# Two accumulators in place of four replicas for the experts' scattered rows

## The diff under test

The tables have one half each. For a pair, TensorE copies the second expert's 48 token numbers to all partitions (`others`, a product with a constant matrix), VectorE compares them with the first expert's token of each partition (`compare`), which gives a 0/1 matrix `same`, and a product of `same` with the hidden rows brings the first expert's hidden row of a shared token to the second expert's slot. A third down product adds it, with the first expert's weights, to the second expert's result row. The first expert's row of such a token is scattered to a row behind the tokens that is not read. The destination indices are formed for each pair instead of for half a turn. After the layer two replicas are added instead of four; GpSimd has no part in that any more.

```diff
-        rep = take(4, SUB, D)
+        rep = take(2, SUB, D)
+        take(2, SUB, D)
...
-        rep_all = take(SEQS, 4, SUB, D)
+        rep_all = take(SEQS, 2, SUB, D)
...
-        spread = sb("spread", [E, P])
+        spread = key[:, CAP:CAP + P]
+        other = key[:, CAP + P:CAP + P + 2 * CAP].rearrange("e (a c) -> e a c", a=2)
+        same = sb("same", [SLOT, 2, CAP])
+        doubled = sb("doubled", [P, 2])
+        left = sb("left", [P, PAIRS])
+        to_trash = sb("to_trash", [P, PAIRS])
...
             for b in range(SEQS - 1):
                 for r in replicas:
-                    queue.dma_start(rep_all[:, b, r], run_rows(acc[1][r // 2], REP * (r % 2) + b * T, SUB))\
+                    queue.dma_start(rep_all[:, b, r], run_rows(acc[1][r], b * T, SUB))\
...
+                for r in range(2):
+                    sp.dma_start(rep[:, r], seq_rows(acc[0][r], b)).then_inc(rep_loaded[r], 16)
...
-                a, b = acc[layer]
-                sp.dma_start(a[N:, :].rearrange("(n p) d -> p n d", p=P),
-                             zero[:, None, :].to_broadcast([P, 2 * REP // P - N // P, D])).then_inc(S["zeroed"], 16)
-                sp.dma_start(b[N:, :].rearrange("(n p) d -> p n d", p=P),
-                             zero[:, None, :].to_broadcast([P, 2 * REP // P - N // P, D])).then_inc(S["zeroed"], 16)
+                for r in range(2):
+                    sp.dma_start(acc[layer][r][N:, :], zero[:]).then_inc(S["zeroed"], 16)
...
-                                            slot_out[0:USED, k, :], None, bounds_check=2 * REP - 1, oob_is_err=True,
+                                            slot_out[0:USED, k, :], None, bounds_check=REP - 1, oob_is_err=True,
...
-                        pool.wait_ge(S["ring_ready"], turn * 2 + (layer * TURNS * 2 + half + 1))
+                        if not last:
+                            pool.wait_ge(S["ring_ready"], turn * 2 + (layer * (TURNS - 1) * 2 + half + 1))
...
-            def combine(b):
-                pool.wait_ge(rep_loaded[2], b * 16)
-                pool.wait_ge(rep_loaded[3], b * 16)
-                pool.sem_inc(S["gated"], 1)
-                pool.tensor_tensor(rep[:, 2], rep[:, 2], rep[:, 3], ALU.add).then_inc(S["rep_half"], 1)
...
-                    act.activation(h2T[0:F, j % 2], bank[0:F, 4 + j % 2, 0:P], ACT.Copy).then_inc(S["h2T_slots"], 1)
+                    act.activation(h2T[0:F, j % 2], bank[0:F, 4 + j % 2, 0:P + CAP], ACT.Copy).then_inc(S["h2T_slots"], 1)
...
+                def others(turn, j, slot, n):
+
+                    pe.wait_ge(S["other_ready"], n)
+                    pe.matmul(bank[:, 4 + j % 2, P:P + CAP], mean_s[0:E, :], other[0:E, j % 2, :],
+                              start=True, stop=True).then_inc(S["other_done"], 1)
+
                 def hidden(turn, j, slot, n):
+                    pe.wait_ge(S["same_ready"], n)
                     pe.wait_ge(S["h2_ready"], n)
                     pe.sem_inc(S["gated"], 1)
-                    pe.transpose(bank[0:F, 4 + j % 2, 0:P], h2[:, j % 2, :], ident_s[:]).then_inc(S["ht_done"], 1)
+                    pe.transpose(bank[0:F, 4 + j % 2, 0:P], h2[:, j % 2, :], ident_s[:])
+                    pe.matmul(bank[0:F, 4 + j % 2, P:P + CAP], h2[0:SLOT, j % 2, :], same[:, j % 2, :],
+                              start=True, stop=True).then_inc(S["ht_done"], 1)

                 def down(turn, j, slot, n):
                     pe.wait_ge(S["h2T_slots"], n)
                     if not (isinstance(n, int) and n <= 2):
                         pe.wait_ge(S["out_ready"], n - 2)
                     wgu, wdn, loaded, count = weights(turn, j, slot)
-                    for e in range(2):
-                        last = pe.matmul(bank[e * SLOT:(e + 1) * SLOT, 6 + j % 2, 0:D],
-                                         h2T[0:F, j % 2, e * SLOT:(e + 1) * SLOT], wdn[:, e * D:(e + 1) * D],
-                                         start=True, stop=True)
-                    last.then_inc(S["down_done"], 1)
-
-                pair_steps(pe.Fori, layer, ((0, rows), (1, gate_up), (2, hidden), (3, down)))
+                    pe.matmul(bank[0:SLOT, 6 + j % 2, 0:D], h2T[0:F, j % 2, 0:SLOT], wdn[:, 0:D], start=True, stop=True)
+                    pe.matmul(bank[SLOT:USED, 6 + j % 2, 0:D], h2T[0:F, j % 2, SLOT:USED], wdn[:, D:2 * D],
+                              start=True, stop=False)
+                    pe.matmul(bank[SLOT:USED, 6 + j % 2, 0:D], h2T[0:F, j % 2, P:P + CAP], wdn[:, 0:D],
+                              start=False, stop=True).then_inc(S["down_done"], 1)
+
+                pair_steps(pe.Fori, layer, ((0, rows), (1, gate_up), (2, hidden), (3, down), (1, others)))
...
+                dve.memset(spread, 0.0)
+                after()
...
-                dve.scalar_tensor_tensor(out=dst_idx[:], in0=tokf[:], scalar=slots_s[:, 1:2], in1=empty[:],
-                                         op0=ALU.add, op1=ALU.add).then_inc(S["idx_ready"], 1)
+                dve.tensor_scalar(left[:], bank[:, TOK_BANK, 0:PAIRS], 1.0 / D, None, ALU.mult)
+                after()
+                dve.tensor_tensor(dst_row[:], tokf[:], empty[:], ALU.add)
+                after()
+                dve.tensor_scalar(to_trash[:], dst_row[:], -1.0, slots_s[:, 1:2], ALU.mult, ALU.add)\
+                   .then_inc(S["idx_ready"], 1)
...
-                    first, last = (isinstance(turn, int) and turn == t for t in (0, TURNS - 1))
                     for k in ks:
-                        if not first:
-                            dve.wait_ge(scattered[k], turn * 16 + 16 * layer * TURNS)
-                        if not last:
-                            dve.wait_ge(gathered[k], turn * 16 + 16 * (layer * TURNS + 1))
+                        dve.wait_ge(gathered[k], turn * 16 + 16 * (layer * TURNS + 1))
                     dve.sem_inc(S["gated"], 1)
-                    at = turn * RING + ks[0]
-                    done = dve.tensor_copy(dst_ring[:, ks[0]:ks[-1] + 1], dst_idx[:, bass.ds(at, len(ks))])
-                    if not last:
-                        done = dve.tensor_copy(src_ring[:, ks[0]:ks[-1] + 1], src_idx[:, bass.ds(at + RING, len(ks))])
-                    done.then_inc(S["ring_ready"], 1)
+                    dve.tensor_copy(src_ring[:, ks[0]:ks[-1] + 1], src_idx[:, bass.ds(turn * RING + (RING + ks[0]), len(ks))])\
+                       .then_inc(S["ring_ready"], 1)
+
+                def another(turn, j, slot, n):
+
+                    dve.tensor_scalar(other[0:E, j % 2, :], firsts[:], ident_s[0:E, bass.ds(turn * (2 * RING) + (2 * j + 1), 1)],
+                                      None, ALU.mult).then_inc(S["other_ready"], 1)
+
+                def compare(turn, j, slot, n):
+
+                    dve.wait_ge(S["other_done"], n)
+                    dve.sem_inc(S["gated"], 1)
+                    dve.tensor_scalar(same[:, j % 2, :], bank[0:SLOT, 4 + j % 2, P:P + CAP],
+                                      left[0:SLOT, bass.ds(turn * RING + j, 1)], None, ALU.is_equal)\
+                       .then_inc(S["same_ready"], 1)
+                    after()
+                    dve.tensor_reduce(doubled[0:SLOT, j % 2:j % 2 + 1], same[:, j % 2, :], AX.X, ALU.add)
...
-                    if j in (0, RING // 2):
+                    if j in (0, RING // 2) and not (isinstance(turn, int) and turn == TURNS - 1):
                         indices(turn, j // (RING // 2))
                     dve.wait_ge(S["down_done"], n)
                     if not (isinstance(turn, int) and turn + j // RING == 0):

                         dve.wait_ge(scattered[slot], turn * 16 + 16 * (layer * TURNS + j // RING))
                     dve.sem_inc(S["gated"], 1)
+                    pair = bass.ds(turn * RING + j, 1)
+                    after()
+                    dve.scalar_tensor_tensor(out=dst_ring[:, slot:slot + 1], in0=doubled[:, j % 2:j % 2 + 1],
+                                             scalar=to_trash[:, pair], in1=dst_row[:, pair], op0=ALU.mult, op1=ALU.add)
                     dve.tensor_copy(slot_out[:, slot, :], bank[:, 6 + j % 2, 0:D]).then_inc(S["out_ready"], 1)

-                pair_steps(dve.Fori, layer, ((1, hidden), (3, rows_out)))
+                pair_steps(dve.Fori, layer, ((1, hidden), (3, rows_out), (1, compare), (0, another)))
...
-                for r in range(1, 4):
-                    dve.wait_ge(loaded[r], count)
-                    dve.sem_inc(S["gated"], 1)
-                    last = dve.tensor_tensor(total if r == 3 else parts(0), parts(0), parts(r), ALU.add)
-                    if r < 3:
-                        after()
-                return last
+                dve.wait_ge(loaded[1], count)
+                dve.sem_inc(S["gated"], 1)
+                return dve.tensor_tensor(total, parts(0), parts(1), ALU.add)
...
+                dve.wait_ge(S["y2_ready"], b)
                 dve.sem_inc(S["gated"], 1)
```

(45 more changed lines are left out.)

## The program it belongs to

```python
# cut from the reference: x (tokens, 256), E = 64 experts, CAP = 48 slots each
buf = jnp.zeros((E, CAP + 1, H), x.dtype).at[se, slot].set(x[tok])[:, :CAP]
h = jax.nn.silu(jnp.einsum('ech,ehf->ecf', buf, w_gate)) * jnp.einsum('ech,ehf->ecf', buf, w_up)
out = jnp.einsum('ecf,efh->ech', h, w_down)
gathered = out[se, jnp.minimum(pos, CAP - 1)] * valid.astype(x.dtype)[:, None]
y = jax.ops.segment_sum(gathered * w, tok, num_segments=Tn)
shared = jax.nn.silu(x @ ws_gate) * (x @ ws_up) @ ws_down
return (y + shared).reshape(orig_shape)
```

## The kernel as it stood

| | before |
|---|---|
| time, median of 3 runs | 782.84 us (779.79 to 786.04) |
| time of the profiled execution | 780.15 us |
| its span | 778.3 us |
| TensorE busy, mean granted clock | 646.2 us (83%), 0.879 |
| VectorE / ScalarE / GpSimd busy | 458.1 / 298.5 / 249.8 us |
| HBM read / written | 77.35 / 35.65 MB |

### Profiler output for the unedited kernel

One profiled execution on the slowest core, in us unless ns is written; L12 is line 12 of the kernel. 1 busy time (PEld: TensorE's weight loads), 2 busy tenths in 40 slices (PEclk: granted clock), 3 DMA queues, 4 the chain that ended last, 5 costly groups with the idle time before them and its releaser, 6 DMA issues.

```text
span 778.3 us, 11220 instructions
## 1 busy us (share of the span) xinstructions
PE 646.2 (83%) x3188; PEld 406.6 (52%) x3188; DVE 458.1 (59%) x1454; ACT 298.5 (38%) x817; POOL 249.8 (32%) x194
## 2 busy tenths in 40 slices
PE   2779999999998798997299999999998679889800
PEld 1335846747577543443147657567677664334300
DVE  5352788888867552345363657977947864233316
ACT  1436265164335442231034357265464544232200
POOL 0102012002002467786141402222212227777720
PEclk9979999999999895579599999999999999575755
DMA  9993010100179838844595011310000984884469
GB/s 312 368 306 108 18 38 34 54 1 34 55 268 354 251 84 216 204 61 55 136 297 152 1 55 36 107 54 34 28 28 19 382 259 106 214 215 58 62 203 356
DMA packets 68366, 109.36 MB, mean 141 GB/s; under 512 B 7368, under 2 KB 46775, under 8 KB 67808
## 3 DMA queue, kind: packets, MB, share of 16 engines
q1 hardware_dynamic: 51392, 88.11, 34.4%
q0 software_dynamic: 11264, 12.31, 10.3%
q10 hardware_dynamic: 5664, 8.39, 3.0%
HBM read 77.35 MB, written 35.65 MB: 145 GB/s over the span
## 4 chain that ended last, share of the span: by engine, by line
PE 47%; DVE 19%; DMA 11%; issue 8%; DVEq 6%; ACT 4%; POOL 3%; ACTq 0%; POOLq 0%; SPq 0%
PE bank L838 11%; PE bank L830 9%; PE bank L1020 6%; PE bank L994 5%; DMA acc<-arena,dst_ring 5%; PE bank L1010 3%; PE bank L1132 3%; DMA arena<-zrows,src_ring 3%; DVE firsts L1305 3%; DMA arena<-acc 3%; PE bank L983 2%; DVEq L1309 2%; POOL arena L494 2%; PE bank L1128 2%; PE bank L1002 1%
## 5 line engine op out<-in xcount | busy, mean ns | idle before, releaser
L838 PE MATMUL bank<-wregion,arena 128*128 128x256 f32 x512 | 114.8, 384 | 3.3 <-DVE arena L1389 2.2
L830 PE MATMUL bank<-arena,wregion 128*128 128x512 f32 x224 | 103.7, 618 | 7.3 <-DVE arena L1206 4.4
L838 PEld LDWEIGHTS bank<-wregion,arena 128*128 128x128 f32 x512 | 98.0, 192 | 20.5 <-issue 3.3
L500 POOL DMA_INDIRECT acc<-arena,dst_ring x64 | 95.1, 1486 | 33.3 <-issue 18.1
L1488 DVE SCALAR_TENSOR_TENSOR arena<-arena,bank 64x96 f32<-64x96 f32 x128 | 40.1, 313 | 110.8 <-ACT arena L705 101.7
L1020 PE MATMUL bank<-wregion,arena 128*128 128x512 f32 x192 | 88.2, 606 | 1.8 <-ACT arena L718 1.4
L494 POOL DMA_INDIRECT arena<-zrows,src_ring x64 | 64.5, 1007 | 36.5 <-issue 22.0
L830 PEld LDWEIGHTS bank<-arena,wregion 128*128 128x128 f32 x224 | 43.3, 198 | 60.3 <-issue 48.9
L1020 PEld LDWEIGHTS bank<-wregion,arena 128*128 128x128 f32 x192 | 35.8, 194 | 42.0 <-issue 35.7
L561 POOL TENSOR_TENSOR arena<-arena 128x512 f32<-128x512 f32 x16 | 21.0, 1312 | 107.4 <-ACT arena L784 107.4
L700 ACT ACTIVATE arena<-bank 128x256 f32<-128x256 f32 x64 | 24.5, 383 | 73.2 <-PE bank L983 73.2
(11 more groups left out here) (194 smaller groups left out, 1135.0 us busy)
## 6 DMA issues: line engine op xcount, KB each, us to landing
wgu_ring<-w_gu SPq DMA_DIRECT2D x38, 384.0 KB, 4.1
arena<-w_gu SPq DMA_DIRECT2D x26, 384.0 KB, 8.2
acc<-zero SPq DMA_DIRECT2D x4, 2304.0 KB, 17.0
arena<-acc SPq DMA_DIRECT2D x18, 512.0 KB, 7.3
wdn_ring<-w_down SPq DMA_DIRECT2D x38, 192.0 KB, 5.7
zrows<-zW SPq DMA_DIRECT2D x8, 640.0 KB, 3.8
arena<-w_down SPq DMA_DIRECT2D x26, 192.0 KB, 4.9
acc<-ybuf SPq DMA_DIRECT2D x8, 512.0 KB, 3.0
```

Source lines behind the costliest of these rows:

```text
L500: pool.indirect_dma_start(a[:, :], bass.IndirectOffsetOnAxis(ap=dst_ring[0:USED, k:k + 1], axis=0), slot_out[0:USED, k, :], None, bounds_c ...
L830: last = pe.matmul(bank[:, dst + m, :], w[:, kb, at + m * P:at + (m + 1) * P], src[:, kb, :], start=(kb == 0), stop=(kb == KB - 1))
L838: last = pe.matmul(bank[:, dst + s // 2, (s % 2) * D:(s % 2 + 1) * D], lhs(s, kb), w[:, kb, :], start=(kb == 0), stop=(kb == blocks_in - 1))
```

## Timing with the edit

Change in run time: +17.1%.

The change makes the kernel slower: 914.91 us (914.49 to 922.1) against 782.24 us, each the median of four executions, a ratio of 1.1713 with a 95% interval of 1.1638 to 1.1788. The span grows from 778.3 to 912.7 us, TensorE's mean granted clock falls from 0.879 to 0.780.

The account below looks back on a forecast made before the run. GpSimd and TensorE were taken to limit the expert stage together. Savings of 16 us gave 767 us at full clock; 18 us lost at half clock gave 785 us; leaning to the first, it predicted 772 us, range 756 to 798 us.

Parts of the forecast that it names:

- The step that failed: the clock: Expert stages: TensorE, being fuller, may stay at full clock, giving 767 us; half clock lasting as now costs 18 us, 785 us.
- the strongest slower case named: Last two turns of each layer: 32 pairs at half clock, 4.4 against 3.1 us, near 807 us; slower by over 1%: 0.24.
- The pair: Expert stages: TensorE's work for one pair of experts with the change, 4.4 us at half clock and 2.6 us at full.
- The added terms: TensorE, per pair at half clock: one more down product, 0.56 us, and two products of 48 columns, 0.4 us.
- The third down product: TensorE, per pair: one more down product costs half of the pair's 1.12 us, so 0.56 us at half clock.
- The two products of 48 columns: TensorE, per pair: two added narrow products, estimated from their width at 0.4 us.
- the change leaves GpSimd's work as it is: Expert stages: gather of 1.01 us and scatter of 1.49 us per pair stay unchanged, 3.1 us with the gaps.
- the two engines limit the stage together: Expert stage: GpSimd at 3.1 us per pair and TensorE at about 2.0 us full, 3.4 us half clock, both bound it.
- The savings: Between the layers and at the end: half of the accumulator loads and two of three sums go, -16 us.
- the stretch between the stages: Between the layers: first sequence's load is halved and retention loses one sum per sequence, 2 and 3.5 us saved.
- The last stretch: Kernel's end: 15.44 us of loading falls by about 7.5 us, the sums of 1.23 us by about 3 us.
- VectorE's new operations lie ahead of their use: Expert stages: VectorE gains four small operations per pair, a step ahead of their use; it is busy a third of the time.

## Looking back

### Why the prediction was wrong

The main cause of the loss is TensorE's clock. With the change TensorE works through both expert stages at half clock (granted 0.50, 1.2 GHz), and there its pair takes 5.43 us, against 3.1 us that GpSimd needs for the pair's gather and scatter. Before, the pair took 3.53 us at half clock and about 2.0 us at full, and the clock came back at times, so that GpSimd set most of the pace: 32 pairs of 3.1 us are 99 of a stage's 109 us. The stages grow by 72.4 and 74.4 us. With nine wide, unread products per layer in the waits at the start of a stage, and the change otherwise untouched, the granted clock of the traced execution stayed at 1.00 in both stages and the kernel took 773.9 us (median of ten, one of them at 852.2 us) instead of 914.9 us.

Point by point:

- **The step that failed: the clock.** The prediction reasoned that "a fuller TensorE has smaller gaps, so it may stay at full clock", and priced half clock, if it lasted as before, at 18 us. TensorE was fuller, at 100% busy for 110 us on end, and it stood at half clock. A row that the prediction used already spoke against the step: from 319 to 340 us of the kernel before, TensorE was busy 21.00 of 21.00 us at 0.50. The time at half clock was also put too low there, at about 40 us a layer; mean clocks of 0.72 and 0.70 over the two stages of 109 us make it about 61 and 66 us, an estimate. Even the strongest slower case named, 32 of the 64 pairs at half clock and 4.4 us, was too mild: nearly all 64 ran so, at 5.43 us. (Its sum is also slightly off: 32 times 1.3 us on 767 us is 809 us, not 807 us.)
- The pair was mis-sized as well, 4.4 us forecast at half clock and 2.6 us at full, measured 5.43 us and 3.05 us. (The added terms, halved, would have given 2.5 us at full.) The third down product was put at half of the two before, 0.56 us; it costs 0.83 us, since those two run side by side and the third runs alone (without it the pair fell from 5.43 to 4.60 us). The two products of 48 columns were put at 0.4 us together by their width; they take 0.59 and 0.48 us. Width was the wrong measure: at half clock two records (TensorE instructions) of 48 columns took 0.59 us where two records of 128 columns took 0.62 us. At full clock the larger pair still just fitted under GpSimd's 3.1 us, so with the clock kept up the time came near the 772 us forecast; as the forecast had 2.6 us there, that is in part luck.
- That the change leaves GpSimd's work as it is held: gather 1.01 us and scatter 1.49 us before and after. That the two engines limit the stage together held before the change only; after it TensorE alone does, and GpSimd is busy 43% of the time.
- The savings, forecast at 16 us in all, came to 13.7 us: with the two accumulators and none of the added products the kernel took 767.0 us against 780.7 us. Of the parts, the stretch between the stages shrank by 2.1 us where 5.5 us was forecast. The last stretch shrank by 10.8 us where 10.5 us was forecast, but by luck: the load took 11.36 us in place of 15.44 us, 4.1 us less and not 7.5 us, and what follows the load shrank by 6.7 us and not 3 us.
- That VectorE's new operations lie ahead of their use held in the steady state: with the added products on constant data, so that they waited for nothing from VectorE, the pair at half clock took 5.42 us, as with it.

How the clock behaves could be read from the change and the variants. It fell in the waits at the start of a stage (in the change 1.20 and 1.59 us in the first, up to 1.43 us in the second) or within 2 us behind them. With the added products of 48 columns and the third down product it then never came back before the pairs were done: not in the change, not without the third product, not with VectorE's first instruction moved ahead, and not in the first stage of the run with the added products on constant data, seven stages in all. In the second stage of that same run it had not fallen, and the same products held the full clock to the end of the pairs. With two wide products more per pair it fell at the start too, but came back by 280 us in the first stage and by 685 us in the second, and that kernel, with more work, took 832.7 us. On the page TensorE: Matmul & The Clock Gate, Part 1 (The HAM clock gate), the Trainium skill says that the throttled clock is the default and activity releases it. The trace agrees for the two wide products, with which the clock came back; in the change TensorE was shown busy for 110 us on end and the clock stayed at 0.50.

What stays open: which property of the added products goes with the clock not coming back (the lone third product, the few columns or the 64-row operands were not told apart, only that it does not come back without the third either; and the kernel before, without any of them, also stood at 0.50 from 298 to 340 us with TensorE busy throughout, and then came back), and why the same short waits drop the clock in one stage and not in another. With VectorE's first instruction moved ahead the longest wait of the second stage, 1.43 us, was gone, and the kernel still took 915.8 us; in its trace the clock had also been at 0.50 shortly before that stage, so this does not tell the waits apart.

### What to carry to other kernels

Read the granted clock beside TensorE's busy share, and price added products at both clocks: work that fits beside another engine at full clock may not fit at half, and the stage then changes hands. Before adding small products to a tuned pipeline, ask what TensorE does in the waits just ahead of it; a few wide, unread products there are an inexpensive test, and here were worth 141 us, in nine of ten executions. Price a product that has no partner by itself and not as half of a pair: here two products side by side took 1.05 us, and the third, alone, 0.83 us.

### What the hardware showed that was not expected

More work made the kernel faster: two products of 128x128 weights and 256 columns per pair cut 914.9 to 832.7 us. One program, the change with its added products on constant data, ran its two like stages at different clocks, 0.50 and 1.00, with a pair of 5.42 and 3.05 us, and in the steady work neither level changed (272 to 440 us and 718 to 810 us). In every stretch of steady work in the stages the granted clock was 0.50 or 1.00; the values between them in the rows are stretches in which it changed.
